# Maximum scores of an attention kernel on the four 64x64 quarters of TensorE, in units of 512 keys

### What does this kernel compute?

```python
h = _rms(x, n1_w)
q = _rms(heads(wq), qn_w)          # (B, 16 heads, T = 1024, 8)
k = _rms(heads(wk), kn_w)
v = heads(wv)
scores = einsum('bhqd,bhkd->bhqk', q, k) * HD ** (-0.5)
scores = where(causal, scores, -inf)
attn = softmax(scores, axis=-1)
ao = einsum('bhqk,bhkd->bhqd', attn, v)...reshape(B, T, C) @ wo.T
x = x + ao                         # then the experts on _rms(x, n2_w)
```

### What does the change do?

An `m` unit now holds at most 512 keys of each pair of heads. Four matmuls go to the four 64x64 quarters of the array: an even pair of heads through the two quarters on the diagonal into one PSUM bank, an odd pair through the two others into the next bank, with the halves of its partitions swapped. The odd pairs' second transposition of queries (`qT2`) goes through the off-diagonal quarters as well, so that it takes two banks. Queries with 768 or 1024 keys get two partial maxima, which a small VectorE operation merges after each group's last unit (4 merges). There are 20 units of 1024 columns in place of 22, and the order and banks in the schedule are changed to fit. Of the schedule the lines up to the last `m` are shown; what follows keeps its order, but `qT2.7@7` becomes `qT2.7@6`. Two lines between the first two changed ones keep their text (`lower.0 hi.3 s2.2@0 e2.1 m.6@4 r1.3 m.7@2 ...` and `mid.3 ... v2.3 m.8@5 most.2 sums.0 qT.3@4 mr.7 most.3`).

```diff
 def max_units():
 
     out = []
     for g, quad in FOURS:
-        keys = 2 * P * (g + 1)
-        step = 2 * CH // keys
-        out += [(g, p, step, keys) for p in range(4 * quad, 4 * quad + 4, step)]
+        for part, k0 in enumerate(range(0, 2 * P * (g + 1), CH)):
+            keys = min(CH, 2 * P * (g + 1) - k0)
+            pairs = 2 * CH // keys
+            out += [(g, p, pairs, part, k0, keys) for p in range(4 * quad, 4 * quad + 4, pairs)]
     return out
...
 more.0 takeV.1 rden.6 r1.1 kq.2@5 rden.7 moreh.1 mid.1 qT.0@6 x1.6 takekq.2 lo.1 x1.7 keyT.0@1 stats.6 stats.7 rms.10 keyT.1@5 takeK.0 more.1 v.2@3
 takeQ.0 rms.11 z.3 seed.2 keyT.2@2 zroot.3 takeK.1 keyT.3@4 rms.12 rms.13 takeK.2 m.0@5 rms.14 zc.3 kn.2 takeV.2 takeK.3 qT.1@2 mr.0 takeQ.1 zT.3@7
 hi.2 m.1@2 takez.3 r1.2 m.2@0 mr.1 mid.2 kq.3@5 moreh.2 lo.2 v.3@7 mr.2 takekq.3 m.3@3 most.0 takeV.3 rms.15 most.1 m.4@6 more.2 rms.16 mr.3 seed.3
-qT2.0@5 qT2.1@1 keyT.4@2 takeQ2.0 takeQ2.1 keyT.5@0 rms.17 takeK.4 rms.18 s2.0@4 rms.19 takeK.5 mr.4 m.5@2 kn.3 e2.0 qT.2@0 mr.5 s2.1@6 takeQ.2
-keyT.6@0 takeQ.3 keyT.7@7 mr.8 takeK.6 m.9@2 takeK.7 qT2.2@1 qT2.3@4 mr.9 takeQ2.2 m.10@6 takeQ2.3 s2.4@0 mr.10 most.4 m.11@4 e2.4 s2.5@2 mr.11 m.12@6
-e2.5 s2.6@0 mr.12 s2.7@2 e2.6 m.13@4 e2.7 m.14@0 mr.13 qT2.4@2 m.15@6 takeQ2.4 v2.4@2 mr.14 v2.5 most.5 m.16@3 mr.15 qT2.5@1 v2.6 takeQ2.5 v2.7 mr.16
-s2.8@5 m.17@0 e2.8 sums.1 back.0@4 mr.17 s2.9@2 m.18@5 e2.9 inverse.0 most.6 m.19@0 heads.0 mr.18 s2.10@2 v2.8@7 e2.10 mr.19 s2.11@5 v2.9 e2.11 m.20@2
-y.0 qT2.6@1 y.1 mr.20 s2.12@5 takeQ2.6 back.1@4 e2.12 m.21@0 s2.13@2 mr.21 s2.14@5 e2.13 v2.10 v2.11 inverse.1 e2.14 most.7 v2.12 heads.1 root.3
-s2.15@0 s2.16@5 s2.17@3 e2.15 v2.13 e2.16 v2.14 y.2 v2.15 e2.17 s2.18@5 s2.19@1 sums.2 e2.18 v2.16@0 v2.17 e2.19 qT2.7@7 aoT.0@3 takeQ2.7 s2.20@4
+qT2.0@4 qT2.1@6 keyT.4@2 takeQ2.0 takeQ2.1 keyT.5@0 rms.17 takeK.4 rms.18 s2.0@4 rms.19 takeK.5 mr.4 m.5@2 kn.3 e2.0 qT.2@0 mr.5 s2.1@6 takeQ.2
+keyT.6@0 takeQ.3 keyT.7@7 mr.8 takeK.6 takeK.7 qT2.2@1 qT2.3@4 takeQ2.2 m.9@6 takeQ2.3 s2.4@0 mr.9 most.4 m.10@4 e2.4 s2.5@2 mr.10 m.11@6 e2.5 s2.6@0
+mr.11 s2.7@2 e2.6 m.12@4 e2.7 m.13@0 mr.12 qT2.4@2 m.14@6 takeQ2.4 v2.4@2 mr.13 v2.5 most.5 m.15@3 mr.14 qT2.5@0 v2.6 takeQ2.5 v2.7 mr.15 s2.8@5 e2.8
+sums.1 back.0@4 s2.9@2 m.16@5 e2.9 inverse.0 most.6 m.17@0 heads.0 mr.16 s2.10@2 v2.8@7 e2.10 mr.17 s2.11@5 v2.9 e2.11 m.18@2 y.0 qT2.6@1 y.1 mr.18
+s2.12@5 takeQ2.6 back.1@4 e2.12 m.19@0 s2.13@2 mr.19 s2.14@5 e2.13 v2.10 v2.11 inverse.1 e2.14 most.7 v2.12 heads.1 root.3 s2.15@0 s2.16@5 s2.17@3
...
-TWO_BANKS = {"s2": 0, "m": 0, "scores": 4, "turn": 4}
+TWO_BANKS = {"s2": 0, "m": 0, "qT2": 0, "scores": 4, "turn": 4}
...
-        mx = sb("mx", [P, NG, PAIRS])
+        mx = sb("mx", [P, NG, PAIRS, 2])
...
         def take_queries2(eng, copy, n):
             g, quad = FOURS[n]
             eng.wait_ge(qT2_done, n + 1)
-            t5 = bank_of("qT2", n)[:, 0:4 * SLOT // 2].rearrange("p (n x) -> p n x", n=4)
-            to = stack(g)[:, 4 * quad:4 * quad + 4, :]
+            t5 = two("qT2", n, 2 * CH).rearrange("p (y c) -> p y c", y=2)[:, :, 0:SLOT]
+            to = qst[:, 4 * quad:4 * quad + 4, g].rearrange("p (i y) h x -> p y i (h x)", y=2)
             if SIDE["takeQ2"][n] == "a":
-                copy(words(to), t5).then_inc(side_signal("takeQ2", n), 1)
+                copy(words(to), t5.rearrange("p y (i x) -> p y i x", i=2)).then_inc(side_signal("takeQ2", n), 1)
             else:
-                copy(to, t5.bitcast(BF16)).then_inc(side_signal("takeQ2", n), 1)
+                copy(to, t5.bitcast(BF16).rearrange("p y (i x) -> p y i x", i=2)).then_inc(side_signal("takeQ2", n), 1)
...
                 elif what == "most":
                     g, quad = FOURS[n]
                     q4 = plane(g, 2)[:, 8 * quad:8 * quad + 8, :].rearrange("p (n a) c -> p n a c", a=2)
-                    m = mx[:, g, 4 * quad:4 * quad + 4].unsqueeze(2).to_broadcast([P, 4, 2])
+                    m = mx[:, g, 4 * quad:4 * quad + 4, 0].unsqueeze(2).to_broadcast([P, 4, 2])
                     pool.wait_ge(m_reduced, M_LAST[n] + 1)
+                    if g >= 2:
+                        pool.wait_ge(m_merged, n - OT * 2 + 1)
                     pool.wait_ge(qT_done, g + 1)
                     pool.tensor_copy(q4[:, :, :, MROW], m).then_inc(most_step, 1)
...
                 elif what == "mr":
-                    g, p, np_, keys = MUNITS[n]
+                    g, p, pairs, part_, _, keys = MUNITS[n]
                     dve.wait_ge(m_scored, n + 1)
-                    v.tensor_reduce(mx[:, g, p:p + np_], two("m", n, np_ * keys).rearrange("p (n k) -> p n k", n=np_),
+                    v.tensor_reduce(mx[:, g, p:p + pairs, part_].rearrange("p (i y) -> p y i", y=2),
+                                    two("m", n, 2 * CH).rearrange("p (y i k) -> p y i k", y=2, k=keys),
                                     AX_X, ALU.max, negate=True).then_inc(m_reduced, 1)
+                    if n in M_LAST and g >= 2:
+                        quad = p // 4
+                        dve.wait_ge(m_reduced, n + 1)
+                        first, second = (mx[:, g, 4 * quad:4 * quad + 4, c] for c in range(2))
+                        v.tensor_tensor(first, first, second, ALU.min).then_inc(m_merged, 1)
...
-            def turn_queries(bank, g, pairs):
+            def turn_queries(bank, g, pairs, odd=0):
 
                 for i, p in enumerate(pairs):
                     for a in range(2):
-                        rr, at = half_rows(a), AT[2] + SLOT * (2 * p + a)
-                        last = nc.tensor.transpose(bank.bitcast(BF16)[rr, i * SLOT:(i + 1) * SLOT], pad[rr, g, at:at + SLOT], identb[rr, rr])
+                        rr, own, at = half_rows(a), half_rows(a ^ odd), AT[2] + SLOT * (2 * p + a)
+                        last = nc.tensor.transpose(bank.bitcast(BF16)[rr, i * SLOT:(i + 1) * SLOT], pad[own, g, at:at + SLOT], identb[own, own])
                 return last
...
                 elif what == "qT2":
                     g, quad = FOURS[n]
                     pe.wait_ge(most_step, MOST * (n + 1))
-                    turn_queries(bank_of(what, n), g, range(4 * quad, 4 * quad + 4)).then_inc(qT2_done, 1)
+                    for odd in range(2):
+                        last = turn_queries(ps[:, BANK[what, n] + odd, :], g, range(4 * quad + odd, 4 * quad + 4, 2), odd)
+                    last.then_inc(qT2_done, 1)
                 elif what == "m":
-                    g, p, np_, keys = MUNITS[n]
-                    both = two(what, n, 2 * CH)
+                    g, p, pairs, part_, k0, keys = MUNITS[n]
                     wait_sides(pe, "takeQ", g)
-                    wait_sides(pe, "takeK", keys // P - 1)
+                    wait_sides(pe, "takeK", (k0 + keys) // P - 1)
                     if n == 0:
                         pe.wait_ge(place_in, 16)
-                    for i in range(np_):
-                        for k0 in range(0, keys, CH):
-                            wdt = min(CH, keys - k0)
-                            at, diag = i * keys + k0, k0 + wdt == keys
-                            for rr in (half_rows(0), half_rows(1)):
-                                last = mm(both[rr, at:at + wdt], stack(g)[rr, p + i, :], kst[rr, p + i, k0:k0 + wdt], start=True, stop=not diag)
-                            for rr in (half_rows(0), half_rows(1)) if diag else ():
-                                last = mm(both[rr, at + wdt - 2 * P:at + wdt], identb[rr, rr], mask_q[rr], start=False, stop=True)
+                    diag = k0 + keys == 2 * P * (g + 1)
+                    for i in range(0, pairs, 2):
+                        quarters = [(odd, half_rows(a), ps[half_rows(a ^ odd), BANK[what, n] + odd, i // 2 * keys:(i // 2 + 1) * keys]) for odd in range(2) for a in range(2)]
+                        for odd, rr, to in quarters:
+                            last = mm(to, stack(g)[rr, p + i + odd, :], kst[rr, p + i + odd, k0:k0 + keys], start=True, stop=not diag)
+                        for _, rr, to in quarters if diag else ():
+                            last = mm(to[:, keys - 2 * P:keys], identb[rr, rr], mask_q[rr], start=False, stop=True)
                     last.then_inc(m_scored, 1)
```

More of the change, by code:

```diff
@@ L189 @@
[L189 to L196, removed]
@@ L197 @@
-weights.13 silu.3 act.25 hb.27@7 weights.14 act.26 hb.28@6 weights.15 act.27 hb.29@0 weights.16 act.28 down.4@3 weights.17 glu.2 act.29 glu.3 down.5@2
-out.4 down.6@1 out.5 down.7@7 out.6 out.7
+keyT.6@0 takeQ.3 keyT.7@7 mr.8 takeK.6 takeK.7 qT2.2@1 qT2.3@4 takeQ2.2 m.9@6 takeQ2.3 s2.4@0 mr.9 most.4 m.10@4 e2.4 s2.5@2 mr.10 m.11@6 e2.5 s2.6@0
+mr.11 s2.7@2 e2.6 m.12@4 e2.7 m.13@0 mr.12 qT2.4@2 m.14@6 takeQ2.4 v2.4@2 mr.13 v2.5 most.5 m.15@3 mr.14 qT2.5@0 v2.6 takeQ2.5 v2.7 mr.15 s2.8@5 e2.8
+sums.1 back.0@4 s2.9@2 m.16@5 e2.9 inverse.0 most.6 m.17@0 heads.0 mr.16 s2.10@2 v2.8@7 e2.10 mr.17 s2.11@5 v2.9 e2.11 m.18@2 y.0 qT2.6@1 y.1 mr.18
@@ new lines @@
```

(13 more changed lines are left out.)

### Where does the old version spend its time?

One profiled execution on the slowest core, in us unless ns is written; L12 is line 12 of the kernel. 1 busy time (PEld: TensorE's weight loads), 2 busy tenths in 40 slices (PEclk: granted clock), 3 DMA queues, 4 the chain that ended last, 5 costly groups with the idle time before them and its releaser, 6 DMA issues.

```text
span 97.1 us, 3270 instructions; the slowest of 8 cores (96.2 to 97.1 us)
## 1 busy us (share of the span) xinstructions
PE 92.2 (95%) x1266; PEld 72.0 (74%) x1266; DVE 80.8 (83%) x268; ACT 64.4 (66%) x154; POOL 30.5 (31%) x83
## 2 busy tenths in 40 slices
PE   5998999999999979999999999999999999999990
PEld 6895857669599959886885865554547779999990
DVE  6268999999999997979999999999983246896981
ACT  1515665256488997998699369257888899766640
POOL 6572463085050295482632710101013020020000
PEclk9999999999999999999999999999999999999999
DMA  2959997000000000000000000000000000000000
GB/s 39 213 123 309 279 296 280 15 0 0 5 8 0 17 7 3 7 17 0 0 0 7 0 0 7 0 0 7 0 7 0 7 0 10 0 0 7 3 27 27
DMA packets 2384, 4.19 MB, mean 43 GB/s; under 512 B 320, under 2 KB 1856, under 8 KB 2368
## 3 DMA queue, kind: packets, MB, share of 16 engines
q1 hardware_dynamic: 1936, 3.64, 13.1%
q10 hardware_dynamic: 432, 0.34, 1.5%
HBM read 3.72 MB, written 0.13 MB: 40 GB/s over the span
## 4 chain that ended last, share of the span: by engine, by line
PE 43%; DVE 27%; POOL 11%; issue 7%; ACT 5%; DMA 4%; DVEq 0%; POOLq 0%; ACTq 0%
PE ps L1319 9%; PE ps L1286 8%; DVE mx L927 7%; PE ps L1255 6%; PE ps L1271 5%; DVE m L847 4%; DMA xs<-in_x 4%; PE ps L1329 4%; DVE psel L861 3%; DVE repl L853 3%; POOL sm L604 3%; PE ps L1095 2%; PE ps L1232 2%; PE ps L1257 2%; DVE tmp L498 2%
## 5 line engine op out<-in xcount | busy, mean ns | idle before, releaser
L927 DVE TENSOR_REDUCE mx<-ps 128x1 f32<-128x768 f32 (+3 forms) x22 | 23.7, 1119 | 0.4 <-PE ps L1257 0.3
L799 ACT ACTIVATE pt<-ps 128x512 f32<-128x512 f32 (+3 forms) x30 | 19.1, 686 | 3.6 <-PE ps L1276 1.9
L1255 PE MATMUL ps<-kst,qst 64*64 64x512 bf16 (+1 forms) x96 | 13.5, 349 | 0.0
L1286 PE MATMUL ps<-pt,vg 128*32 128x128 f32 (+3 forms) x240 | 10.3, 299 | 0.0
L1186 PE MATMUL ps<-xT,qT 128*128 128x512 f32 (+3 forms) x24 | 9.2, 497 | 0.4 <-ACT qT L728 0.3
L1201 PE MATMUL ps<-vo,pselT 128*128 128x129 f32 x72 | 9.0, 277 | 0.0
L1201 PEld LDWEIGHTS ps<-vo,pselT 128*128 128x128 f32 x72 | 8.5, 191 | 0.8 <-ACT prob L741 0.6
L1271 PEld LDWEIGHTS ps<-qst,kst 64*128 64x128 bf16 x240 | 5.4, 94 | 4.6 <-issue 1.4
L741 ACT ACTIVATE prob<-ps,negm 128x128 f32<-128x128 f32 (+7 forms) x8 | 5.8, 742 | 4.2 <-DVE repl L853 3.8
L1271 PE MATMUL ps<-qst,kst 64*128 64x64 bf16 (+3 forms) x240 | 8.4, 196 | 0.2
L1257 PE MATMUL ps<-cst,identb 64*64 64x256 bf16 x64 | 8.4, 269 | 0.0
(11 more groups left out here) (174 smaller groups left out, 212.4 us busy)
## 6 DMA issues: line engine op xcount, KB each, us to landing
w<-in_wts SPq DMA_DIRECT2D x1, 1024.0 KB, 11.1
w<-in_wts SPq DMA_DIRECT2D x1, 962.0 KB, 8.3
xq<-in_xp SPq DMA_DIRECT2D x1, 640.0 KB, 5.1
xs<-in_x SPq DMA_DIRECT2D x2, 128.0 KB, 3.8
xs<-in_x SPq DMA_DIRECT2D x1, 256.0 KB, 5.5
cst<-in_place SPq DMA_DIRECT2D x1, 160.0 KB, 8.4
w<-in_wqkvo ACTq DMA_DIRECT2D x1, 132.0 KB, 3.7
w<-in_wqkvo ACTq DMA_DIRECT2D x1, 128.0 KB, 4.2
```

The costliest lines, as they stand in the source:

```text
L799: nc.scalar.activation(pt[:, n % NPT, :, :, 0:wdt], two("s2", n, 2 * CH).rearrange("p (a n q) -> p a n q", a=2, n=4)[:, :, :, 0:wdt], ACT. ...
L927: v.tensor_reduce(mx[:, g, p:p + np_], two("m", n, np_ * keys).rearrange("p (n k) -> p n k", n=np_), AX_X, ALU.max, negate=True).then_inc( ...
L1255: last = mm(both[rr, at:at + wdt], stack(g)[rr, p + i, :], kst[rr, p + i, k0:k0 + wdt], start=True, stop=not diag)
L1286: last = mm(bank[32 * i:32 * i + 32, :, at:at + half], vg[:, kb, 4 * quad + i, :], pt[:, n % NPT, :, i, 0:half], start=first, stop=final)
```

### How long did it take before?

| | before |
|---|---|
| time, median of 3 (lowest, highest) | 98.96 us (98.94, 99.0) |
| span of the profiled execution, slowest core | 97.1 us |
| spans of the 8 cores in it | 96.2 to 97.1 us |
| granted TensorE clock, all cores | 1.000 |
| PE busy, share of the span | 92.2 us (95%) |
| DVE (VectorE) busy | 80.8 us (83%) |
| ACT (ScalarE) busy | 64.4 us (66%) |
| POOL (GpSimd) busy | 30.5 us (31%) |
| DVE reductions to maxima, L927, x22 | 23.7 us, mean 1119 ns |
| PE score matmuls of `m`, L1255, x96 | 13.5 us |
| PE mask matmuls of `m`, L1257, x64 | 8.4 us |

### Faster or slower?

Change in run time: +8.3%.

| | before | after |
|---|---|---|
| time, median of 4 (lowest, highest) | 98.95 us (98.85, 99.0) | 108.07 us (106.45, 108.4) |
| ratio after to before, 95% interval | | 1.0835 (1.0761 to 1.091) |
| span of the profiled execution, slowest core | 97.1 us | 106.5 us (core 4) |
| spans of the 8 cores | 96.2 to 97.1 us | 102.9 to 106.5 us |
| granted TensorE clock, mean of each core | 1.000 on all | 0.918 to 0.983 |

The kernel is 8.4% slower by the ratio.

A forecast was written before the change was run, and what follows sets the result against it. The prediction took VectorE as the limit where the change acts, then TensorE. Merges 0.75, waits 1.7, 0.3 and 1.1, less the old gap 0.3, gave 3.5; less 0.4 slack, 98.96 + 3.1, about 102.1 us, range 100.2 to 103.4.

The forecast's parts named there:

- the waits for banks: Second turning of queries, now two banks wide, waits for banks still being reduced: 1.7, 0.3 and 1.1 us.
- VectorE's gap before unit 5: qT2.1 waits for unit 4's reduction, with keyT.4, keyT.5, copies, s2.0 and m.5 behind it; VectorE starves about 1.7 us.
- that before unit 9: qT2.3 in banks from 4 waits for unit 8: about 0.3 us.
- that before the last unit: qT2.6 waits for unit 18, with a copy, s2.12 and the last unit behind it: about 1.1 us.
- A merge: Small VectorE operation, taken as 0.25 us each with its wait; three ahead of the last unit add 0.75 us.
- the sum: Delay of the last unit's end: 0.75 + 1.7 + 0.3 + 1.1 - 0.3 (old gap) = 3.5 us.
- VectorE is the limit where the change acts: VectorE runs without a gap to the last maximum, 0.31 us wait aside; its reductions cost about the same sum after.
- TensorE's time saved: Four quarters at once halve a unit's 0.66 us, about 6 us in all, most of it becoming waiting.
- The way to the other side: TensorE limits from 64 to 71 us, last unit ends 1 us earlier: 97.9 us; faster by over 0.2%: chance 0.09.
- The end follows the last unit: From the last unit's end (71.0 us) the chain lies on TensorE, its work unchanged; its start sets the end.
- slack: Allowance behind the last unit's end: 0.4 us taken off the 3.5 us delay.

The follow-up runs named there:

- the filled one: The changed kernel plus 91 matmuls of unread zeros ahead of places where TensorE waits for second banks and reductions: 103.98 us, ratio 1.0528.

### Why the direction was right and the size wrong

The forecast was that the kernel becomes slower, 102.1 us in a range of 100.2 to 103.4; the kernel took 108.07 us against 98.95, with a ratio of 1.0835. Two steps failed: the waits for banks were put too low, and the fall of TensorE's clock that comes with them was left out. By the ratios, 1.0 of the 8.4% is left with both gone, 4.2 are the waits at full clock and 3.1 the clock.

**Main cause: waits for second banks. Confirmed, and undersized.** The prediction said that the second turning of queries, now two banks wide, would stand in TensorE's order before banks still being reduced, and would starve VectorE. The kernel before with these bank claims alone, and nothing else of the change, took 105.88 us (1.0715). In the changed kernel with zeros multiplied in the waits, where the clock stayed at 1.00, the ratio was 1.0528; with the turning back in one bank and a thin stretch filled with such zeros it was 1.0105. The difference, 4.2%, is what the second banks cost at full clock; VectorE's gaps before unit 5 (2.20 us) and before the last unit (1.57 against 0.17) make 3.6 us of it. The zeros themselves delay nothing there: those ahead of the second item of the turning end at 50.73 us, and it starts at 50.82, when unit 4 has been reduced. The terms, as they measured at full clock: VectorE's gap before unit 5 was put at 1.7 us and was 2.20; that before unit 9 at 0.3 and was 0.38; that before the last unit at 1.1 and was 1.57. The gap before unit 9 was put down to the turning's second bank, which is wrong: with the turning in one bank it was 0.41 us, as unit 9 itself takes a bank that unit 8 still holds. A merge was put at 0.25 us and adds 0.20 between two reductions. A gap of 0.32 us later on and smaller ones were not foreseen, nor was TensorE's own wait of 1.58 us ahead of the first turning. From the first reduction's start to the last one's the kernel before took 27.64 us (43.42 to 71.06), the filled one 32.63 (43.16 to 75.79): 5.0 us more, where the sum had 3.5. At full clock the forecast was thus already missed: 1.0528 times 98.95 us is 104.2, over the upper bound of 103.4.

**What the prediction left out: the clock.** It priced every matmul behind a wait at the rate that it had before; this is the larger of the two steps that failed. TensorE worked for 0.99 of the 4 us before 51 us on the slowest core, then got a clock of 0.59 for 3 us; the 16 transpositions behind the wait took 1.89 us on another core in place of 1.07, and the gap before unit 5 grew from 2.20 to 3.50 us there. On the slowest core the clock fell again at 68 us and stayed low for most of 14 us. With 91 matmuls of zeros in the waits the clock stayed up, and the ratio went from 1.0835 to 1.0528: about 3 us of the loss (108.07 to 103.98 us by the medians, about 4). The range had no room for it.

**The waits and the clock add up, and the quarters feed the second.** The clock falls without the bank waits too: with the turning in one bank the kernel took 101.71 us, six of eight cores lost clock, and 25 matmuls of zeros brought the ratio from 1.0299 to 1.0105. With the turning in one bank, no zeros and the first pass through the diagonal quarters alone, so with more work on TensorE, it was 1.0193 and the clock stayed up. Halving TensorE's work where VectorE limits thus made TensorE wait more (it was busy for 1.40 of the 2 us from 62 to 64, against 2.00 through the diagonal alone), and then slow (clock 0.50 from 66 us on, against 1.00) just before the stretch in which it is the limit itself.

**VectorE is the limit where the change acts: right.** With the waits for second banks and the clock falls removed the change still costs 1.0%: TensorE's time saved does not come back as a gain over the kernel before. The way to the other side that the prediction named, 97.9 us with the waits falling into time saved, is ruled out by the same run, which is slower than that without these waits. The gain was there and was small: four quarters are worth 0.9% over two when the clock holds, so that the best case was to give back half of what the new units, order and merges cost (1.0193 down to 1.0105). The last 1% is seen in part: the last reduction starts 0.90 us later than before (28.54 us after the first, against 27.64), with gaps of 0.41, 0.32 and 0.17 us in place of one of 0.31 and one merge of 0.20 us between reductions. The gap of 0.41 comes from the new order and banks, as said above. No run changed units, order or merges by themselves.

**The end follows the last unit: right.** From the last reduction's start to the end of the span the kernel before took 26.0 us (97.1 - 71.06), the changed one 26.3 on the core with one clock fall (103.2 - 76.92) and the filled one 26.3 (102.1 - 75.79). The prediction called this work unchanged and took off 0.4 us for slack; there was none, and 0.3 us came on top in the kernels with merges. The fourth merge (0.16 us) stands there; no run took it out.

### What carries over to other kernels?

When an item in an in-order engine's program takes one more buffer, ask for each occurrence who reads that buffer last and what stands behind the item; here two bank numbers were worth 3.6 points (1.0835 to 1.0472), a part of them through the clock. When a change makes TensorE idle, in waits or by being quicker where another engine limits, price the matmuls behind the thin stretch at half clock as well, or keep TensorE busy. Making the engine that is not the limit faster was worth 0.9% here, and it was not free.

### What did the runs show of the hardware?

- In the changed kernel the clock fell after stretches in which TensorE stood idle for at most 1.59 us at a time, but was busy for little in all: 0.99 of the 4 us from 47 to 51 on core 4 (clock 1.00) and 0.88 on core 3 (0.94, as the fall had begun), in which stood the end of a unit of the first pass and two groups of 8 transpositions. It fell to 1.2 GHz, the lower of its two levels, on some cores and not on others of the same execution and the same program: with the turning in one bank, spans of 97.7 us (clock 1.000) and 99.9 us (0.965) stand side by side. The Trainium skill, TensorE: Matmul & The Clock Gate, Part 1, has the same two levels, given by how busy the engine has lately been. The stretches above agree with that, but busy time alone does not tell the cores apart: with the turning in one bank the slowest core and the fastest were both busy for 1.40 and 0.91 us of the 4 from 62 to 66, and only on the first did the clock fall.
- Matmuls of zeros, whose result nobody reads, were enough to hold the clock at 0.998 or more on all 8 cores in all four executions of the changed kernel, and in three of the four with the turning in one bank; in the fourth, cores 0 to 3 had 0.936 to 0.942.
- The four 64x64 quarters do work at once. TensorE's timeline of the changed kernel (core 3) and then of the one before, each for one set of 512-column matmuls and its masks:

```profile
76.35 0.41 PE L1180 MATMUL ps<-kst,qst 64*64 64x512 bf16 x4
76.59 0.28 PE L1182 MATMUL ps<-cst,identb 64*64 64x256 bf16 x4
```

```profile
47.58 0.40 PE L1255 MATMUL ps<-kst,qst 64*64 64x512 bf16 x2
47.82 0.27 PE L1257 MATMUL ps<-cst,identb 64*64 64x256 bf16 x2
```

From the first matmul's start to the first mask's it is 0.24 us in both, for four matmuls and for two. The Trainium skill, TensorEngine Tiling (Array Packing), PSUM Bottleneck, warns that tiling quickens TensorE and not the emptying of PSUM; here the reductions stayed at 1.22 us for 1024 columns, as before the change, and the kernel with the clock held and the waits for second banks gone was not faster than before.
